# Attention kernel, stage 6: exponentials times values issued for two key blocks in a row, with six tiles of exponentials and a new order

## What was changed

Once per pair of key blocks, four tiles of exponentials are awaited, and the plan then places two `a8` one straight after the other, with no other TensorE work between them. The context attention has one key block, so nothing is paired there. The pool P6 has six tiles in place of five. The values of streams 2 and 3 and the pools R6 and P6 move to other places in SBUF, and the pool G6 (128x512, for outputs, transposed inputs and normalized rows) has what is left over: seven buffers in place of nine. The order of stage 6 is planned with other parameters, with biases by the name of a piece as well as by its kind. The instructions themselves and the data they work on are the same. The tile-shape marks ("r", "c") enter no modelled time in stage 6, as `keep` is None there.

```diff
 ORDER = {
-    "6": dict(lag=0.0395, weight=0.0032, even=0.0016, held=0.2624, table=1.3751, apart=55.0617, spread=0, seed=7767, stagger=13.3148, bias=dict(T=0.244, S=-0.259, VTA=-0.191, TVb=-0.054, A=-0.534, VG=-0.932, G=-0.369, TA=-0.046, TAb=-0.043, TAV=0.203, TVAV=0.253, TVV=0.107, V=-0.062, TVG=0.358, TVA=0.238), turns=((53, 150, 0.0), (419, 456, 0.0), )),
+    "6": dict(lag=0.0336, weight=0.0, even=0.0028, held=0.134, table=1.3751, apart=55.0617, spread=0.0197, seed=4462, stagger=13.3148, turns=((70, 8703, 0.0), (1169, 6022, 0.0), (2457, 6365, 0.0), (2799, 7856, 0.0), ), keep=None, bias=dict(T=0.244, S=-0.259, VTA=-0.191, TVb=-0.054, A=-0.534, VG=-0.932, G=-0.369, TA=-0.046, TAb=-0.043, TAV=0.203, TVAV=0.253, TVV=0.107, V=-0.062, TVG=0.358, TVA=0.238, rpa=-0.04, vc=-0.144, rx=0.192, rps=-0.096, mw=-0.599, md=0.067, v8=-0.324, fx1=-0.046)),
...
-                key += self.bias.get(x[1].kind, 0.0)
+                key += self.bias[x[1].name] if x[1].name in self.bias else self.bias.get(x[1].kind, 0.0)
...
-        P6 = Bufs([carve(1024).rearrange("p (a q) -> p a q", a=2) for _ in range(5)])
+        for e in six:
+            e.V8 = cos[e.i].ar[:, 4096:4960] if e.i < 2 else wB[:, LCOLS + 864 * (e.i - 2):LCOLS + 864 * (e.i - 1)]
+            e.V8 = e.V8.rearrange("p (k q r) -> p k q r", k=4, q=8)
+        spare[1][1] += 1728
         R6 = Bufs([carve(1536) for _ in range(3)])
+        P6 = Bufs([carve(1024).rearrange("p (a q) -> p a q", a=2) for _ in range(6)])
         for e in six:
-            e.V8 = cos[e.i].ar[:, 4096:4960] if e.i < 2 else carve(864)
-            e.V8 = e.V8.rearrange("p (k q r) -> p k q r", k=4, q=8)
             e.y = carve(512).rearrange("p (t d) -> p t d", t=4)
...
-            for g, k in items:
-                n = min(128, nk - 128 * k)
-                while len(hold) < 2:
-                    yield
-                ps = [hold.pop(0), hold.pop(0)]
-                tp = ps[1][1]
-                first, end = g % 2 == 0 and k == 0, g % 2 == 1 and k == nc_ - 1
-                if first:
-                    (acc,), t = yield Want([("T", .97)], [banks.last], tp)
-                else:
-                    _, t = yield Want([("T", .97)], [], tp)
-                emit("a8", c, l, n0, g, k, n, [P for P, _ in ps], acc, vkeys, cross, first, end)
-                for P, _ in ps:
-                    P6.give(P, t[0])
...
+            for g in range(4):
+                for k0 in range(0, nc_, 2):
+                    ks = list(range(k0, min(nc_, k0 + 2)))
+                    while len(hold) < 2 * len(ks):
+                        yield
+                    ps = [hold.pop(0) for _ in range(2 * len(ks))]
+                    tp = ps[-1][1]
+                    first, end = g % 2 == 0 and k0 == 0, g % 2 == 1 and ks[-1] == nc_ - 1
+                    chain = [("T", .12 + .88 * len(ks), "c")]
+                    if first:
+                        (acc,), t = yield Want(chain, [banks.last], tp, name="a8")
+                    else:
+                        _, t = yield Want(chain, [], tp, name="a8")
+                    for k in ks:
+                        two_ = ps[2 * (k - k0):2 * (k - k0) + 2]
+                        emit("a8", c, l, n0, g, k, min(128, nk - 128 * k), [P for P, _ in two_], acc, vkeys, cross,
+                             first and k == k0, end and k == ks[-1])
+                        for P, _ in two_:
+                            P6.give(P, t[0] - .88 * (ks[-1] - k))
```

More of the change, by code:

```diff
@@ L26 @@
 ORDER = {
-    "0": dict(lag=0.2288, weight=0.0059, even=0.0252, held=0.1836, table=2.6335, apart=0.0, spread=1.1533, seed=5033, stagger=0, bias=dict(A=-0.569, TVAV=0.375, TV=1.519, TVV=-0.294, VG=-0.166, V=-0.115, TA=0.509, TAV=0.712, TVG=0.193, VGVTV=0.199, TVb=-0.012), turns=(), turn=0.1788, keep=0.0),
-    "1": dict(lag=0.092, weight=0.0059, even=0.0578, held=0.0181, table=0.4459, apart=60, spread=0.4535, seed=3245, bias=dict(A=-0.167, TVA=1.007, VG=-0.088, TV=0.613, T=0.017, S=-0.688, TAV=0.599, TA=0.245, VTA=-0.617, G=-0.051, V=0.151, TVV=-0.053), turns=(), keep=0.1701),
@@ L29 @@
-    "2": dict(lag=0.1051, weight=0.0869, even=0.0112, held=0.0148, table=3.8853, apart=79.7054, spread=0, seed=6934, bias=dict(S=0.338, TAV=-0.222, TVV=-0.473, TAb=0.317, TVA=-0.135, VTV=0.073, TVAV=-0.045, T=0.087, TA=0.013, VTA=-0.004, VGVTV=-0.035), turns=(), keep=0.1826),
-    "3": dict(lag=0.0519, weight=0.2689, even=0.0003, held=0, table=1.5015, apart=9.6377, spread=0.0, seed=6502, bias=dict(TA=0.2, T=-0.615, S=0.96, VG=-1.263, TVb=-0.441, TAV=0.396, V=0.115, A=0.443, G=-0.007, TVG=0.863, TVV=-0.148, TVA=-0.394), turns=((139, 784, 0.3), (155, 662, 1.0), (397, 673, 0), ), turn=0.0489, keep=0.2653),
@@ L31 @@
-    "4": dict(lag=0.0827, weight=0.0782, even=0.0072, held=0.0117, table=1.5571, apart=19.5039, spread=0, seed=4421, bias=dict(T=-0.006, VG=-0.176, A=0.076, VGVTV=0.259, TVA=0.218, TAV=0.235, G=-0.112), turns=((167, 626, 0.0), (336, 803, 0), (2446, 354, 1.0), ), keep=0.1759),
-    "5": dict(lag=0.0459, weight=0.0146, even=0.0061, held=0.012, table=3.6948, apart=0, spread=0.3107, seed=2311, bias=dict(G=0.872, TVA=-0.769, TAV=0.748, S=0.899, VG=-1.033, TV=0.596, T=1.359, V=-1.043, TA=0.476, TVAV=0.305, VTA=0.117), turns=(), shift=-24.819, keep=0.0),
@@ L33 @@
-    "6": dict(lag=0.0395, weight=0.0032, even=0.0016, held=0.2624, table=1.3751, apart=55.0617, spread=0, seed=7767, stagger=13.3148, bias=dict(T=0.244, S=-0.259, VTA=-0.191, TVb=-0.054, A=-0.534, VG=-0.932, G=-0.369, TA=-0.046, TAb=-0.043, TAV=0.203, TVAV=0.253, TVV=0.107, V=-0.062, TVG=0.358, TVA=0.238), turns=((53, 150, 0.0), (419, 456, 0.0), )),
+    "0": dict(lag=0.2288, weight=0.0059, even=0.0252, held=0.1836, table=2.6335, apart=0.0, spread=1.1533, seed=5033, stagger=0, turns=(), turn=0.1788, keep=0.0, bias=dict(A=-0.569, TVAV=0.375, TV=1.519, TVV=-0.294, VG=-0.166, V=-0.115, TA=0.509, TAV=0.712, TVG=0.193, VGVTV=0.199, TVb=-0.012)),
@@ new lines @@
+    "1": dict(lag=0.092, weight=0.0059, even=0.0578, held=0.0181, table=0.4459, apart=60, spread=0.4535, seed=3245, turns=(), keep=0.1701, bias=dict(A=-0.167, TVA=1.007, VG=-0.088, TV=0.613, T=0.017, S=-0.688, TAV=0.599, TA=0.245, VTA=-0.617, G=-0.051, V=0.151, TVV=-0.053)),
+    "2": dict(lag=0.1051, weight=0.0869, even=0.0112, held=0.0148, table=3.8853, apart=79.7054, spread=0, seed=6934, turns=(), keep=0.1826, bias=dict(S=0.338, TAV=-0.222, TVV=-0.473, TAb=0.317, TVA=-0.135, VTV=0.073, TVAV=-0.045, T=0.087, TA=0.013, VTA=-0.004, VGVTV=-0.035)),
@@ new lines @@
+    "3": dict(lag=0.0519, weight=0.2689, even=0.0003, held=0, table=1.5015, apart=9.6377, spread=0.0, seed=6502, turns=((139, 784, 0.3), (155, 662, 1.0), (397, 673, 0), ), turn=0.0489, keep=0.2653, bias=dict(TA=0.2, T=-0.615, S=0.96, VG=-1.263, TVb=-0.441, TAV=0.396, V=0.115, A=0.443, G=-0.007, TVG=0.863, TVV=-0.148, TVA=-0.394)),
+    "4": dict(lag=0.0827, weight=0.0782, even=0.0072, held=0.0117, table=1.5571, apart=19.5039, spread=0, seed=4421, turns=((167, 626, 0.0), (336, 803, 0), (2446, 354, 1.0), ), keep=0.1759, bias=dict(T=-0.006, VG=-0.176, A=0.076, VGVTV=0.259, TVA=0.218, TAV=0.235, G=-0.112)),
@@ new lines @@
+    "5": dict(lag=0.0459, weight=0.0146, even=0.0061, held=0.012, table=3.6948, apart=0, spread=0.3107, seed=2311, turns=(), shift=-24.819, keep=0.0, bias=dict(G=0.872, TVA=-0.769, TAV=0.748, S=0.899, VG=-1.033, TV=0.596, T=1.359, V=-1.043, TA=0.476, TVAV=0.305, VTA=0.117)),
+    "6": dict(lag=0.0336, weight=0.0, even=0.0028, held=0.134, table=1.3751, apart=55.0617, spread=0.0197, seed=4462, stagger=13.3148, turns=((70, 8703, 0.0), (1169, 6022, 0.0), (2457, 6365, 0.0), (2799, 7856, 0.0), ), keep=None, bias=dict(T=0.244, S=-0.259, VTA=-0.191, TVb=-0.054, A=-0.534, VG=-0.932, G=-0.369, TA=-0.046, TAb=-0.043, TAV=0.203, TVAV=0.253, TVV=0.107, V=-0.062, TVG=0.358, TVA=0.238, rpa=-0.04, vc=-0.144, rx=0.192, rps=-0.096, mw=-0.599, md=0.067, v8=-0.324, fx1=-0.046)),
@@ L205, with __init__ @@
 class Want:
-    def __init__(self, chain, bufs=(), after=0.0, bulk=False):
+    def __init__(self, chain, bufs=(), after=0.0, bulk=False, name=None):
         self.chain, self.bufs, self.after, self.bulk = chain, bufs, after, bulk
         self.kind = "".join(step[0] for step in chain) + ("b" if bulk else "")
+        self.name = name
 class Plan:
@@ L1297, in ln6 @@
             n = uid()
-            _, t = yield Want([("V", 1.35), ("G", 1.3)], after=t)
+            _, t = yield Want([("V", 1.35), ("G", 1.3)], after=t, name="ln")
             emit("ln", c, n, c.y, 128)
-            (z,), t = yield Want([("G", 3.15) if by == "G" else ("V", 1.4)], [G6], t[1])
+            (z,), t = yield Want([("G", 3.15) if by == "G" else ("V", 1.4)], [G6], t[1], name="lng")
             emit(*(("lng", c, n, c.y, v4(z.ap), z) if by == "G" else ("lnz", c, n, c.y, v4(z.ap), z, 128)))
-            (u, zt), t = yield Want([("T", .6), ("A", .69)], [banks, G6], t[0])
+            (u, zt), t = yield Want([("T", .6), ("A", .69)], [banks, G6], t[0], name="lnt6")
```

(59 more changed lines are left out.)

## The program it belongs to

```python
def _attn(q, k, v, mask):
    scores = jnp.einsum('bqhd,bkhd->bhqk', q, k) / np.float32(np.sqrt(HD))
    scores = jnp.where(mask[:, None, None, :], jnp.float32(-jnp.inf), scores)
    w = jax.nn.softmax(scores, axis=-1)
    return jnp.einsum('bhqk,bkhd->bqhd', w, v)
for i in range(NL):                                    # NL = 6
    xn = _adaln(x, noise_emb, n1_w[i], n1_b[i])
    q, k, v = jnp.split(xn @ qkv_w[i].T, 3, axis=-1)   # then _rope on q and k, heads split
    x = x + _attn(q, k, v, src_mask).reshape(B, L, D) @ so_w[i].T
    ...                                                # attention over 77 context keys, then
    x = x + (gelu(xn @ f1_w[i].T + f1_b[i]) @ f2_w[i].T + f2_b[i])
```

## The kernel as it stood

| what | value |
|---|---|
| median of 3 runs | 3950.52 us (3947.68 to 3950.71) |
| span of the profiled execution | 3942.7 us |
| PE busy over the span | 3477.1 us (88%) |
| DVE busy | 2487.8 us (63%) |
| ACT busy | 2260.2 us (57%) |
| POOL busy | 1390.7 us (35%) |
| chain that ended last, by engine | PE 55%, DVE 23%, ACT 6%, POOL 6%, DMA 4%, issue 3% |
| PE busy, tenths, in 40 slices | 7877999998899899989976888988888988988888 |

### One profiled run, no edit

How to read it: one execution, slowest core, us unless ns; L and a number is a source line. 1 busy time by engine, 2 the same in 40 slices (tenths; PEclk the granted TensorE clock), 3 DMA queues, 4 the chain that set the end, 5 groups by cost and what they waited for, 6 DMA issues and landing times.

```text
span 3942.7 us, 59447 instructions
## 1 busy us (share of the span) xinstructions
PE 3477.1 (88%) x23094; PEld 1602.2 (41%) x23094; DVE 2487.8 (63%) x4794; ACT 2260.2 (57%) x3263; POOL 1390.7 (35%) x1395
## 2 busy tenths in 40 slices
PE   7877999998899899989976888988988988988888
PEld 5667343444734444445541222332333332332334
DVE  6653544454365445544659778777777778777745
ACT  5524554553355545544213777767777777777774
POOL 4343434444245213520022243443443443442322
PEclk8989999999999999999986999999999999999998
DMA  3021100001110110011121021121121121121100
GB/s 124 12 72 55 49 17 23 7 18 49 58 37 23 29 34 6 23 48 34 33 55 51 20 66 34 54 56 41 52 59 41 51 56 43 52 60 40 41 25 20
DMA packets 154203, 164.32 MB, mean 42 GB/s; under 512 B 42233, under 2 KB 126409, under 8 KB 152214
## 3 DMA queue, kind: packets, MB, share of 16 engines
q1 hardware_dynamic: 150852, 154.23, 13.9%
q0 software_dynamic: 3072, 6.30, 0.5%
HBM read 67.42 MB, written 12.59 MB: 20 GB/s over the span
## 4 chain that ended last, share of the span: by engine, by line
PE 55%; DVE 23%; ACT 6%; POOL 6%; DMA 4%; issue 3%; SPq 2%; DVEq 0%; POOLq 0%; ACTq 0%
PE ps L2007 7%; PE ps L2023 7%; PE ps L2216 5%; DVE c0sm L2980 4%; DVE c1sm L2980 3%; ACT wA L2465 2%; PE ps L2055 2%; PE ps L2202 2%; PE ps L1948 2%; PE ps L2260 2%; PE ps L2160 2%; PE ps L2252 2%; PE ps L1890 2%; PE ps L1880 2%; PE ps L2010 2%
## 5 line engine op out<-in xcount | busy, mean ns | idle before, releaser
L2465 ACT ACTIVATE wA<-ps 128x1024 f32<-128x1024 f32 (+1 forms) x766 | 766.1, 1023 | 239.0 <-PE ps L2202 233.3
L2980 DVE TENSOR_REDUCE c0sm<-ps 128x2 f32<-128x1024 f32 x384 | 454.9, 1218 | 123.9 <-PE ps L2160 122.3
L2980 DVE TENSOR_REDUCE c1sm<-ps 128x2 f32<-128x1024 f32 x384 | 456.0, 1219 | 102.0 <-PE ps L2160 99.9
L2756 DVE TENSOR_REDUCE c1sm<-ps 128x2 f32<-128x1024 f32 x128 | 152.9, 1220 | 158.4 <-PE ps L1972 156.0
L2465 ACT ACTIVATE wB<-ps 128x1024 f32<-128x1024 f32 (+1 forms) x194 | 198.3, 1022 | 70.5 <-PE ps L2202 69.0
L2756 DVE TENSOR_REDUCE c0sm<-ps 128x2 f32<-128x1024 f32 x128 | 152.2, 1220 | 101.4 <-PE ps L1972 99.5
L2216 PE MATMUL ps<-wA,c1m 128*18 128x512 f32 (+1 forms) x1228 | 205.6, 610 | 3.9 <-ACT wA L2465 2.3
L1742 PE MATMUL ps<-CST 128*128 128x256 bf16 x1357 | 192.8, 295 | 10.3 <-DMA CST<-in_cst 7.5
L2202 PE MATMUL ps<-c1ar 64*128 64x512 bf16 (+1 forms) x864 | 168.0, 391 | 27.4 <-DVE c0sm L2980 9.8
L2202 PE MATMUL ps<-c0ar 64*128 64x512 bf16 (+1 forms) x864 | 167.2, 391 | 25.6 <-DVE c1sm L2980 7.6
L3117 POOL TENSOR_SCALAR c0sm<-c0sm 128x4 f32<-128x4 f32 x40 | 7.8, 196 | 507.9 <-DVE c0sm L2537 507.6
(11 more groups left out here) (959 smaller groups left out, 7977.0 us busy)
## 6 DMA issues: line engine op xcount, KB each, us to landing
c0ar<-c0m SPq DMA_DIRECT2D x216, 128.0 KB, 2.4
c1ar<-c0m SPq DMA_DIRECT2D x216, 128.0 KB, 2.4
c0m<-c0m SPq DMA_DIRECT2D x288, 64.0 KB, 2.0
c0m<-rscr SPq DMA_DIRECT2D x96, 128.0 KB, 3.0
c1m<-rscr SPq DMA_DIRECT2D x96, 128.0 KB, 3.0
wA<-in_x SPq DMA_DIRECT2D x1, 4112.0 KB, 21.5
wA<-in_x SPq DMA_DIRECT2D x1, 4096.0 KB, 12.7
wA<-in_lay SPq DMA_DIRECT2D x3, 1090.0 KB, 5.2
```

Source lines behind the costliest of these rows:

```text
L2465: e.activation(P.ap[0:n, :, :], u.ap[0:n, :].rearrange("p (a q) -> p a q", a=2), ACT.Exp, scale=S8).then_inc(*A(("P8", n0, s, k), free=[u]))
L2756: e.tensor_reduce(c.sm[:, 2 * (g % 2), 2 * j:2 * j + 2], u.ap.rearrange("p (h k) -> p h k", h=2)[:, :, 0:n], AX, ALU.max, negate=True).the ...
L2980: e.tensor_reduce(c.mneg[:, j, :, s // 4, s % 4], u.ap.rearrange("p (a k) -> p a k", a=2), AX, ALU.max, negate=True).then_inc(*V(free=[u]))
```

## A guess before measuring

The prediction took TensorE to bound the kernel in stage 6. Pairs would save at most 192 x 0.19 = 36 us, some 55% of it arriving: 3950.5 - 20 = 3930 us, range 3890 to 3962 us.

## Measured

The kernel now needs 1.6% more time.

The changed kernel takes 4013.6 us (median of 4 runs, 4011.3 to 4016.2) against 3949.1 us before: a ratio of 1.0157, with a 95% interval of 1.0144 to 1.0170. It is 64 us slower, where 20 us faster was forecast.

The account below looks back on a forecast made before the run.

Parts of the forecast that it names:

- TensorE bounds the stage, so time taken from it reaches the rest.: Stage 6: TensorE busy 444 of 500 us, ScalarE's exponentials wait almost only for score matmuls, so TensorE savings should reach others.
- 192 pairs save 0.19 us each, 36 us.: Self-attention's products with the values: pairing key blocks saves turns of 0.09 and 0.10 us, at most 36 us on TensorE.
- 55% of that arrives, 20 us.: End of the kernel: some 55% of 36 us arrives, given TensorE idle time, other engines' chains and tied-up tiles.
- The strongest way to the other side: stalls of 0.3 us in each pair, 3972 us.: Six-tile pool, four streams: exponentials and score matmuls stall, 58 us lost against 36 saved; slower by over 0.2%: chance 0.21.
- The new order can add or take some 15 us.: Stage 6: the new order moves everything else too, adding or taking some 15 us, which widens the range.

## Afterwards

### Why the prediction was wrong

**Main cause of the measured outcome: the order before is one that ends unusually well, and the new plan loses that.** The kernel's order comes from a greedy planner, and its parameters before gave a plan in which the last two batch elements end their sixth layer 10 us apart. In the changed kernel they end 52 us apart, and the last element runs alone: 42 of the 71 us between the two profiled spans. That this needs nothing of the change is shown by moving one parameter of the old plan from 0.2624 to 0.265: 4000.2 us, 51 us slower, the third element's end where it was and the last one 65 us behind it. That this ending is what costs there is shown by preferring the last element in the sixth layer of that same plan: 3961.9 us, 9 us behind the kernel before for 51. For the changed kernel itself no such preference was tried, so there its 42 us are read from the trace and not shown by a run; 26 us more lie in a slower stage ahead of the third element's end, and why it is slower stays open. The memory part of the change alone (six tiles of exponentials for five, other places, one general buffer fewer; 4008 us) and the new parameters alone (3988 us) lose 59 and 39 us without any pair, and in both the last two elements are again far apart, 55 and 39 us. All ten kernels with another plan that were run have them 38 to 65 us apart.

**"TensorE bounds the stage, so time taken from it reaches the rest."** The first half held (440 of 500 us busy after, too). The second didn't. With the pairs undone alone the kernel took 4013.0 us, and with them 4013.6 us: nothing reached the end. The time saved came back as idle time on TensorE itself, 286 us in the stage for 254.

**"192 pairs save 0.19 us each, 36 us."** Right in kind and size. Against the same kernel with single products, 187 turns out of a product with the values are gone at 0.11 us each and 143 turns from a score product into one at 0.09 us, about 34 us, and the trace has the halves of a pair 0.43 us apart with no turn between them. The Trainium skill, TensorEngine Tiling (Array Packing), Key Properties, says that changing the tiling mode drains TensorE; the trace agrees, with 0.09 us on the way in and 0.10 us on the way out, as read before the change.

**"55% of that arrives, 20 us."** This failed by a term that was taken too small. The forecast had a pair hold four of six tiles and thin the choice; it left out that a pair is 1.84 us in which no score product can start, longer than an exponential (1.02 us). ScalarE falls to 43% busy in a pair, from 79% in a single product, while VectorE stays near 87%. In front of score products TensorE then stands idle for 149 us in place of 115, as much more as the turns save. Between 2150 and 3850 us that idle time grew from 82 to 116 us, and 30 of these 34 us are waits for ScalarE's exponentials: the score products now come 2.5 in a row on average, for 2.1, faster than ScalarE takes them. ScalarE's own waits for score products fell, from 361 to 287 us in that stretch. That the length of the pair is what bunches them is read from these numbers; no run changed the length by itself. With eight tiles, awaiting four tiles but placing the two products apart took 14 us more than single products, within what a new plan can do by itself, and placing them adjacent another 77 us. With the old parameters and six tiles the kernel with pairs took 63 us more than the one without. The planner's model, which knows nothing of the clock, has 49 and 68 us of these two.

**"The strongest way to the other side: stalls of 0.3 us in each pair, 3972 us."** Its sign was right and its mechanism in part: with the new parameters TensorE's idle time grew by 32 us over 192 pairs, about 0.17 us each. But in sum the pairs came to zero there, and the loss came from elsewhere.

**"The new order can add or take some 15 us."** This is the step that put the result outside the range. Five kernels with single products and another plan took between 27 and 63 us more than before: 27 us with the new parameters and eight tiles, 39 us with the new parameters and five, 51 us with one old parameter moved, 59 us with the memory part of the change and 63 us with the memory part and the new parameters. A sixth, in which the last element was preferred by hand, took 9 us more. It is no spread around zero, because the order before isn't a typical one. (The forecast also counted seven general buffers for nine; they are seven for eight.) Of 28 moves of one old number by 1 or 2% (lag, weight, even, held, table, apart, stagger), the planner's model puts 17 between 6 and 47 us behind the old order, ten less than 5 us behind it, and one, apart raised by 2%, 7 us ahead; of these only held = 0.265 was run. How much of the pairs' price a longer search could win back stays open; with the new parameters the pairs cost nothing at six tiles and 91 us at eight.

**The clock is part of the loss.** From the stage's first score product on, TensorE stood at the lower of its two clocks for 126 us before, 191 us after, and for 280 and 294 us in the two slowest kernels, both with adjacent pairs. Pairs alone don't set it: the changed kernel with its pairs undone has 225 us. For the change that is 65 us more, of which at most half, 33 us, is lost. The Trainium skill, TensorE: Matmul & The Clock Gate, Terms, prices time at a reduced clock at that time times the share of pulses left out, which at half rate is the same half; here part of that time is idle anyway, so it is a bound.

### What to carry to other kernels

Where a fixed order comes from a search, a change to one piece replans everything, so price it against a control that replans without the change (a parameter moved by 1%), not against the best order found so far. The kernel's own planner put the stage's end 60 us later for the change, against 62 us in the trace, before anything had run: print what the planner already knows. It is a rough guide only: it put the same kernel without pairs 25 us ahead, and that took the same time. And before joining two pieces of the bounding engine to save a turn, compare the joined length with how long the engines that it feeds can go on with what they have: in pairs of 1.84 us, ScalarE with its exponentials of 1.02 us stood idle for more than half of the time, and TensorE then waited for it.

### What the runs showed of the hardware

TensorE, busy for 87% of the stage, still spends 126 of 1874 us of it at the lower clock, 58 us of them in one piece at the stage's start (2077 to 2135 us). The share grows faster than the time: 6% more stage time with adjacent pairs at eight tiles (1991 us for 1874) came with 294 us at the lower clock, more than twice as much, most of it in short pieces all through the stage. The planner has no clock in it. It put that stage at 1963 us, 27 us short, and the kernel with the one number moved at 1906 us for 1923 in the trace. In the three kernels with the least time at the lower clock (126, 147 and 154 us) it was off by 7, 5 and 0 us; with 280 us, in the kernel with the old parameters and pairs, it was 38 us short.
